# The x units of a decoder's in-projection ordered by halves, with the first half's step sizes beside the second half

## The edit

The x units come by halves: all eight words for the first half of the tokens, then the same eight for the second. Split weights of all eight x words are kept (a second tensor of four slots, `win_split2`, holds words 4 to 7). The small projection of the first half is then complete after eight units; its norm, its transposition and the step-size blocks 0 to 3 are issued among the units of the second half. The loads, the banks of the blocks, the split of the second half's input and GpSimd's order follow from that.

```diff
-UNITS = []
-for _m in range(MD):
-    UNITS += [(_m, 0), (_m, 1)]
+UNITS = [(_m, _h) for _h in range(2) for _m in range(MD)]
...
-SP_AT = 20
+SP_AT = 18
...
+        def word_of(p, e):
+            return win_s2[:, e, p - 4, :] if 4 <= p < MD else win_s[:, e, p % 4, :]
+        def word_used(p):
+            return LAST[p - MD if p < MD + 4 else p - 4] + 1
         def dt_bank(M):
-            return bank[(6, 7, 3, 4, 5)[M % 5]]
+            return bank[(6, 7, 3, 5)[M % 4] if M < MD else (4, 6, 7, 3, 5)[(M - MD) % 5]]
...
@@ loads
-            load(wring[:, 1, :], win[WORD[1]], S.w_in1)
-            for k in range(KD):
-                load(xTh[:, 1, k, :], xT[1, :, k, :], (S.xT_in4, S.xT_in5, S.xT_in6, S.xT_in7)[k])
-            load(wx_sb, wx, S.wx_in)
...
-            for p in range(2, 16):
+            for p in range(1, 16):
+                if p == 4:
+                    load(wx_sb, wx, S.wx_in)
+                    for k in range(KD):
+                        load(xTh[:, 1, k, :], xT[1, :, k, :], (S.xT_in4, S.xT_in5, S.xT_in6, S.xT_in7)[k])
...
@@ TensorE
-            for n in range(SP_AT):
+            for n in range(len(UNITS)):
                 in_proj(n)
...
-            ssm_turn(0)
-            for M in range(first_dt(0)):
-                dt_proj(M)
-            for n in range(SP_AT, len(UNITS)):
-                in_proj(n)
-                if n == SP_AT:
+                if 2 <= n < 2 * MD + 2:
+                    ssm_proj(n - 2)
+                if n == 11:
+                    ssm_turn(0)
+                if n == 12:
+                    for M in range(4):
+                        dt_proj(M)
+                if n == 17:
+                    dt_proj(4)
+                    dt_proj(5)
+                if n in (18, 19):
+                    dt_proj(n - 12)
+                if n == 20:
                     ssm_turn(1)
-                for M in range(first_dt(n - SP_AT), min(first_dt(n - SP_AT + 1), 2 * MD)):
-                    dt_proj(M)
+                if 21 <= n < 2 * MD + 13:
+                    dt_proj(n - 13)
@@ ScalarE
             for n in range(SP_AT):
                 in_out(n)
+                if 1 <= n <= KD:
+                    x_high(1, n - 1)
...
+                if n == 9:
+                    square(0)
+                if n == 11:
+                    turned_ssm(0)
+                if n == 13:
+                    abs_dt(0)
+                    abs_dt(1)
+                if n == 14:
+                    abs_dt(2)
+                    abs_dt(3)
+                    for M in range(4):
+                        exp_dt(M)
+                if n == 17:
+                    square(1)
+            for M in range(4, 2 * MD):
+                if M in (6, 7):
+                    in_out(M + 12)
+                if M == MD:
+                    in_out(20)
+                    turned_ssm(1)
+                if M >= MD:
+                    in_out(M + 13)
+                abs_dt(M)
                 exp_dt(M)
-                if M == 8:
+                if M == MD:
                     ln_dt(0)
                     ln_dt(4)
-            abs_next(2 * MD + 1)
+            in_out(29)
             ln_dt(8)
             ln_dt(12)
+            in_out(30)
+            in_out(31)
             act.wait_ge(S.in_evac, 2 * MD)
             for h in range(2):
-                av(g[:, h * MD + 2:(h + 1) * MD, :], g[:, h * MD + 2:(h + 1) * MD, :], ACT.Silu)
+                av(g[:, h * MD + 1:(h + 1) * MD, :], g[:, h * MD + 1:(h + 1) * MD, :], ACT.Silu)
@@ GpSimd
+            for p in range(MD):
+                rest_in(p)
+                if p >= 4:
+                    k = p - 4
+                    rest_of(xin[:, 1, 1, k, :], xTh[:, 1, k, :], xin[:, 0, 1, k, :], S.xs_hi, KD + k + 1, S.xs_lo1)
             ssm_rstd(0)
-            rest_in(10)
+            for p in range(MD, MD + 3):
+                rest_in(p)
             ssm_rstd(1)
-            for p in range(11, 16):
-                rest_in(p)
-            for M in range(12):
+            rest_in(11)
+            rest_in(12)
+            for M in range(2):
                 step_size(M)
+            rest_in(13)
+            for M in range(2, 5):
+                step_size(M)
+            rest_in(14)
+            step_size(5)
+            rest_in(15)
+            step_size(6)
+            step_size(7)
             step_in(0)
             step_in(1)
             for i in range(2 * MD * GS):
...
-                if e == 0 and k in (2, 4, 6, 8):
-                    step_size(11 + k // 2)
+                if e == 0 and k in (2, 4, 6):
+                    for M in ((8, 9, 10, 11), (12, 13), (14, 15))[k // 2 - 1]:
+                        step_size(M)
@@ VectorE
-            for h in range(2):
-                ssm_stats(h)
-            for h in range(2):
-                ssm_normed(h)
-            turned_rest(0)
-            for M in range(3):
-                relu(M)
-            for M in range(2 * MD):
-                if M == 10:
+            for c in range(2 * MD):
+                convolve(c)
...
+                if c == 9:
+                    ssm_stats(0)
+                if c == 10:
+                    ssm_normed(0)
+                if c == 11:
+                    turned_rest(0)
+                if c in (12, 13):
+                    relu(2 * c - 24)
+                    relu(2 * c - 23)
+                if c in (14, 15):
+                    for M in (2 * c - 28, 2 * c - 27):
+                        one_plus(M)
+                    for M in (2 * c - 28, 2 * c - 27):
+                        rounding(M)
+                    for M in (2 * c - 28, 2 * c - 27):
+                        base(M)
+            relu(4)
+            relu(5)
+            ssm_stats(1)
+            for M in range(4, 2 * MD):
+                if M == 14:
                     dve.wait_ge(S.bc_out, 32)
                 one_plus(M)
-                if M:
+                if M > 4:
                     base(M - 1)
-                if M == 1:
+                rounding(M)
+                if M == 5:
+                    ssm_normed(1)
+                if M == 6:
                     turned_rest(1)
-                if M + 3 < 2 * MD:
-                    relu(M + 3)
-                rounding(M)
+                if M + 2 < 2 * MD:
+                    relu(M + 2)
```

More of the change, by code:

```diff
@@ L52 @@
 WSLOT = {i: p for p, i in enumerate(WORD)}
-UNIT_OF = {u: n for n, u in enumerate(UNITS)}
 GATE_AT = {u: n for n, u in enumerate([u for u in UNITS if u[0] >= MD])}
-SP_AT = 20
+SP_AT = 18
 KVL = 8
@@ L156, in decoder_kernel @@
         with nc.sbuf_tensor("gap3", [P, 48 * KB], F32), nc.sbuf_tensor("win_split", [P, 16 * KB], F32R) as win_split, \
-                nc.sbuf_tensor("gap4", [P, 100 * KB], F32), nc.sbuf_tensor("in_split", [P, 32 * KB], F32R) as in_split:
+                nc.sbuf_tensor("gap4", [P, 48 * KB], F32), nc.sbuf_tensor("win_split2", [P, 16 * KB], F32R) as win_split2, \
+                nc.sbuf_tensor("gap6", [P, 36 * KB], F32), nc.sbuf_tensor("in_split", [P, 32 * KB], F32R) as in_split:
             pass
@@ L191, in decoder_kernel @@
         xin = in_split[:, :].rearrange("p (i h k n) -> p i h k n", i=2, h=2, k=KD)
+        win_s2 = win_split2[:, :].rearrange("p (i s n) -> p i s n", i=2, s=4)
         win_s = win_split[:, :].rearrange("p (i s n) -> p i s n", i=2, s=4)
@@ L224, in decoder_kernel @@
         ssmT = sb("ssmT", [3 * RK, 2, HT], F32R)
-        ssmB = part(20, 2 * HT).rearrange("p (h t) -> p h t", h=2)
+        ssmB = part(28, 2 * HT).rearrange("p (h t) -> p h t", h=2)
         ssmd = part(46, HB * (3 * RK + NS)).rearrange("p (b c) -> p b c", b=HB)
@@ L352, in emptied @@
             if i < MD:
-                return S.conv_done, 2 * i + h + 1
+                return S.conv_done, h * MD + i + 1
             return S.in_evac, GATE_AT[i, h] + 1
-        def first_dt(i):
-            return 3 + 4 * i // 3
         def by_dve(k, c):
@@ L388, in _ @@
                     load(wring[:, 0, :], win[WORD[0]], S.w_in0)
-            load(wring[:, 1, :], win[WORD[1]], S.w_in1)
-            for k in range(KD):
-                load(xTh[:, 1, k, :], xT[1, :, k, :], (S.xT_in4, S.xT_in5, S.xT_in6, S.xT_in7)[k])
-            load(wx_sb, wx, S.wx_in)
-            for i in range(3):
-                load(wdt_sb[i * RK:(i + 1) * RK, :], wdt, S.wx_in)
-            for p in range(2, 16):
+            for p in range(1, 16):
[3 more added lines that the diff above has]
+                        load(xTh[:, 1, k, :], xT[1, :, k, :], (S.xT_in4, S.xT_in5, S.xT_in6, S.xT_in7)[k])
+                    for i in range(3):
+                        load(wdt_sb[i * RK:(i + 1) * RK, :], wdt, S.wx_in)
                 if p >= 4:
@@ L488, in in_proj @@
                         pe.wait_ge(S.xs_lo, k + 1)
-                    if n == 1:
+                    if n == MD:
                         pe.wait_ge(S.xs_lo1, k + 1)
-                    last = mm3(bank[n % 3][:, :], [win_s[:, e, WSLOT[i] % 4, k * P:(k + 1) * P] for e in range(2)],
```

(114 more changed lines are left out.)

4 lines of the change are left out of this document (removed).

## The program it belongs to

```python
proj = hidden_states @ W_in.T                    # 512 -> 2 * 1024
x, gate = (proj[..., :D_IN], proj[..., D_IN:])
xc = conv_b
for j in range(K):                               # K = 4 taps along the tokens
    xc = xc + conv_w[:, j] * xpad[:, j:j + L, :]
x = silu(xc)
ssm = x @ W_x.T
ts, Bm, Cm = rms(ssm[..., :R]), rms(ssm[..., R:R + N]), rms(ssm[..., R + N:])   # R = 32, N = 16
dt = softplus(ts @ W_dt.T + b_dt)
# for every token: state = state * exp(dt * A) + dt * x * Bm;  y = sum(state * Cm)
y = (y + x * D) * silu(gate)
out = y @ W_out.T
```

## Baseline

| | |
|---|---|
| time, median of 3 runs | 1453.95 us (1453.43 to 1455.32) |
| the profiled execution's own time | 1458.55 us |
| its span | 1456.8 us |
| TensorE busy | 1306.5 us, 90% of the span |
| VectorE busy | 926.1 us, 64% |
| ScalarE busy | 739.0 us, 51% |
| GpSimd busy | 645.6 us, 44% |
| mean granted TensorE clock | 0.964 of full speed |

### Profiler output for the unedited kernel

The page is one execution under the profiler, slowest core; times in us unless marked ns, Lnnn a source line. Parts: engine busy times, 40 slices in busy tenths (PEclk is TensorE's granted clock), DMA queues, the critical chain, the costliest instruction groups (busy, mean ns, idle before and its releaser), DMA issues.

```text
span 1456.8 us, 18322 instructions
## 1 busy us (share of the span) xinstructions
PE 1306.5 (90%) x6432; PEld 938.0 (64%) x6432; DVE 926.1 (64%) x1690; ACT 739.0 (51%) x1436; POOL 645.6 (44%) x471
## 2 busy tenths in 40 slices
PE   6996678878789889888999997999999899999996
PEld 4875566666666654443555554678888788787874
DVE  3667688888889875886544444554444465555566
ACT  4458989999888850221232222444444434444441
POOL 2124998888888721212721112443333343233321
PEclk9998799999999999998999997899999999999999
DMA  4101200022000052002000000222122122122110
GB/s 140 37 24 58 116 1 1 1 88 88 1 1 1 1 159 82 15 0 69 26 22 22 1 15 22 80 88 65 66 72 73 44 87 73 58 64 68 51 51 29
DMA packets 29642, 71.46 MB, mean 49 GB/s; under 512 B 3408, under 2 KB 3664, under 8 KB 27632
## 3 DMA queue, kind: packets, MB, share of 16 engines
q1 hardware_dynamic: 29552, 70.30, 14.8%
HBM read 68.12 MB, written 2.16 MB: 48 GB/s over the span
## 4 chain that ended last, share of the span: by engine, by line
PE 65%; DVE 12%; ACT 11%; issue 5%; POOL 5%; DMA 1%; SPq 0%; DVEq 0%; POOLq 0%; ACTq 0%
PE psum L476 9%; PE psum L478 9%; PE psum L477 9%; ACT arena L910 7%; ACT psum L910 4%; PE psum L858 4%; PE psum L728 4%; PE psum L885 4%; PE psum L549 3%; PE psum L722 3%; DVE arena L1577 2%; PE psum L563 2%; PE psum L574 2%; POOL arena L1309 2%; PE psum L639 2%
## 5 line engine op out<-in xcount | busy, mean ns | idle before, releaser
L1577 DVE TENSOR_TENSOR_SCAN arena<-psum,arena 128x512 f32<-128x512 f32 x256 | 298.6, 1209 | 59.7 <-ACT psum L910 57.6
L1309 POOL TENSOR_TENSOR arena<-arena 128x1024 f32<-128x1024 f32 x128 | 300.1, 2365 | 47.5 <-DVE arena L1577 47.1
L1254 POOL TENSOR_TENSOR w_split<-arena,w_split 128x512 fp32r<-128x512 f32 x128 | 168.1, 1330 | 311.6 <-ACT w_split L910 311.5
L549 PE MATMUL psum<-prm,arena 128*128 128x128 f32 x1024 | 168.5, 292 | 76.0 <-DVE arena L1577 43.9
L910 ACT ACTIVATE arena<-psum,ssmC 128x256 f32<-128x256 f32 x480 | 193.0, 512 | 40.1 <-PE psum L549 39.8
L549 PEld LDWEIGHTS psum<-prm,arena 128*128 128x128 f32 x1024 | 116.4, 145 | 144.5 <-DVE arena L1577 67.7
L910 ACT ACTIVATE arena<-psum 128x512 f32<-128x512 f32 (+3 forms) x164 | 92.4, 574 | 196.5 <-PE psum L728 53.7
L910 ACT ACTIVATE arena<-arena 128x512 f32<-128x512 f32 (+2 forms) x86 | 63.2, 738 | 224.0 <-DVE arena L1796 224.0
L910 ACT ACTIVATE psum<-arena,amat 128x508 f32<-128x508 f32 x256 | 173.3, 743 | 0.7 <-DVE arena L1577 0.5
L910 ACT ACTIVATE arena<-psum,prm 128x512 f32<-128x512 f32 (+1 forms) x130 | 90.4, 707 | 146.6 <-PE psum L478 82.1
L563 PE MATMUL psum<-prm,arena 128*128 128x128 f32 x1024 | 138.1, 279 | 0.1
(11 more groups left out here) (225 smaller groups left out, 2427.2 us busy)
## 6 DMA issues: line engine op xcount, KB each, us to landing
arena<-wq SPq DMA_DIRECT2D x64, 256.0 KB, 2.5
arena<-wo SPq DMA_DIRECT2D x64, 256.0 KB, 3.0
arena<-bc_scratch SPq DMA_DIRECT2D x8, 1024.0 KB, 4.7
arena<-win SPq DMA_DIRECT2D x16, 256.0 KB, 2.7
arena<-xT SPq DMA_DIRECT2D x8, 256.0 KB, 6.3
x_tok<-xtok SPq DMA_DIRECT2D x1, 2048.0 KB, 9.3
arena<-wout SPq DMA_DIRECT2D x8, 256.0 KB, 5.8
arena<-ctxtok SPq DMA_DIRECT2D x1, 2048.0 KB, 7.9
```

Source lines behind the costliest of these rows:

```text
L549: last = nc.tensor.transpose(hT[:, c, b % 2, e, :], hst[:, (2 * k + e) % 4, b * L:(b + 1) * L], ident)
L1254: gp.tensor_tensor(out_, whole, hi.bitcast(F32), ALU.subtract).then_inc(done, 1)
L1309: gp.tensor_tensor(bu[:, i % 4, :, :], dtu[:, (2 * j + e) % 4, :].unsqueeze(1).to_broadcast([P, NG, HT]), Brep[:, q * NG:(q + 1) * NG, :], ...
L1577: v.tensor_tensor_scan(hst[:, i % 4, :], dA[:, i % 3, :], bu[:, (k // NG * 2 + e) % 4, k % NG, :], 0.0, ALU.mult, ALU.add).then_inc(S.scan ...
```

## A guess before measuring

Up to the first scan, stages follow one another and end on ScalarE's last sequence, GpSimd's step sizes ending about then. 1453.95 less 12.5 (earlier scans) and 2 (scan) gives near 1439.5; predicted 1440 us, from 1434 to 1449.

## Timing with the edit

The edit saved 1.2% of the run time.

The changed kernel takes 1435.72 us (median of 4 runs, 1434.82 to 1438.35) where the kernel before takes 1453.8 us (1453.43 to 1455.32): a ratio of 0.9877 with a 95% interval from 0.9860 to 0.9894, 18.1 us less. Run again unaltered beside the later experiments it gave 1437.53 us and 0.9883 (0.9864 to 0.9901). The profiled execution took 1434.82 us, with a span of 1433.0 us; TensorE is busy for 1298.1 us (91%), and its mean granted clock is 0.971.

What follows compares the result with a forecast made beforehand.

Steps and rivals of the forecast that it cites:

- VectorE's surplus: In the last x units: VectorE's work beyond a unit's time, counted against the gain, with no size given.
- Four blocks leave VectorE's chain: Step-size chain before the first scan: four blocks moved into VectorE's idle time beside the x units, 9.8 us.
- The norm, about 3 us: Before the step sizes: only the first half's norm precedes them, the second's runs beside blocks; about 3 us, an estimate.
- The start, up to 5 us: First x units: TensorE's 4.9 us wait for the second half's input goes, giving back up to 5 us.
- From the last gate copy to the first decay, 15.5 us: End of the stage before the scans: 14.3 us before, about 15.5 now, with two copies behind the logarithms.
- 2 us in the scan from products made early: In the scan: GpSimd enters with four products made, which may give 2 us.
- The way to the other side: Before the scans: inserted blocks delay convolutions and TensorE starves; scans 3 us later, 1457 us; chance of slower 0.07.
- Words starved behind the logarithms: Last words' splits queue behind step sizes that need a logarithm and starve TensorE; part of the 1457 us case.

## Afterwards

### Why the prediction was right

The forecast was 1440 us, from 1434 to 1449, by a scan that starts 12 to 13 us earlier and 2 us within the scan. Measured were 1435.72 us, a first scan 18.8 us earlier in the profiles (16.5 in a second profile of the changed kernel) and 1.7 us within the scan. The path was right; the time lies near the lower end of the range because gains were put too low and the stretch behind the last gate copy too long. The listed terms also do not add up to the 12 to 13 us: 9.8, 3 and 5 us of gain less 2.6, 4 and 1 us are 10.2, with nothing yet for VectorE's surplus. The 12 to 13 come from the last gate copy, forecast 13.4 us earlier, and the 15.5 us behind it.

**The main cause.** Work that had stood behind the last x unit now runs beside the x units of the second half: the norm of the first half and four step-size blocks. From the copy of the twelfth x unit to the first scan it took 92.3 us before and 80.0 us after. Kernels with parts of the change, one part added after another, give the steps: 93.6 us with the new order of units alone, 91.9 with the logarithms also ahead of the last two copies, 87.0 with the first half's norm also beside the units (and GpSimd's new order), 80.0 with the four blocks there as well. So in the traces the norm is worth 5.0 us and the blocks 6.9, of which up to 2.7 us come from idle time and a longer silu that the kernel without the early blocks brought itself. The start gives 4.2 to 6.6 us more (the twelfth copy came at 60.2 us before, at 53.7 and 56.0 us in the two profiles of the changed kernel). The medians of these kernels (1451.36, 1446.27, 1442.43 and 1437.53 us, the last the changed kernel measured beside the third) fall in the same order, but by steps of 5.1, 3.8 and 4.9 us, so the size of a single step is not sure.

**Four blocks leave VectorE's chain, 9.8 us, less 4 us of waiting and two table loads of 1.3 us.** The step was right, its net of 3.2 us too small. With the blocks put back behind the x units the first scan came 6.9 us later, measured from the same x unit (4.2 to 6.9 for the blocks themselves), and the kernel took 1442.43 us in place of 1437.53. A first kernel of that kind seemed to say 9 to 11 us, but it had a wait of 5.27 us on VectorE that its own order had made. What took the difference from 9.8 was not measured apart; the two more loads (10 in place of 8) and the held-up convolutions are candidates.

**The norm, about 3 us.** In the traces the term was too small: 5.0 us. By the times it is 3.8 us, with intervals that overlap. The kernel before had VectorE busy for only 5.03 us of the 14 between 78 and 92 us, in which ScalarE's square, GpSimd's power, the transposition and its split followed one another for both halves. That waiting, not the length of the norm's own operations, looks like its price; no run takes the two apart.

**The start, up to 5 us.** Right, and it varies: the copy of the twelfth x unit came 6.6 us earlier in one profile of the changed kernel and 4.2 in another. TensorE's wait of 4.9 us for the second half's split input is gone, since the second unit no longer needs it. The clock differs as well: between 14 and 30 us its mean was 0.79 of full speed before, 1.00 and 0.89 in the two profiles after. The order of the loads has no part in it; with the second half's input loaded first as before the time was the same (1437.87 us).

**From the last gate copy to the first decay, 15.5 us.** This is the term that was most mis-sized. The last copies were forecast near 124 us and came at 122.3 (124.7 in the second profile), but the first decay followed 10.6 us behind, not 15.5. The prediction had the two copies behind the logarithms, yet it counted the logarithms' time after the last copy and added 1.2 us for the late copies. In the changed kernel the logarithms run while TensorE still multiplies the last two units. With the logarithms moved behind the copies, the last copy came at 124.86 and the decay at 140.05, 15.2 us, and the kernel took 1442.17 us. The exchange is worth that only together with the shorter chain: in the kernel with the order alone it shortened the stretch by 1.6 us.

**2 us in the scan from products made early.** The size was right (1.7 us in the profiles), the reason was enough but not needed: with GpSimd's old order put back the scan took the same 373.2 us. Earlier logarithms or GpSimd's new order each do it alone.

**The way to the other side.** Convolutions held up by the blocks were there in small: TensorE was busy 18.30 of 20 us between 70 and 90 us, standing 1.70 us for a share of the small projection, and in two kernels the unit behind that wait took 1.6 us longer at a lower clock. Putting the blocks' closing operations behind the last convolution, with ScalarE's last copies moved to VectorE and a later first share of the small projection, took that wait away and gave 1432.24 us. Words starved behind the logarithms did not show: every wait of the changed kernel's unit matmuls but 0.1 us (8.6 in all) is the one for the first word (8.5).

### What to carry to other kernels

Where a serial stretch (a norm, a transposition, a table load) stands between two busy stages, read from the windows view how long the limiting engine idles there: that idle time, and not only the sum of the small operations, is what an order by halves can give back. Here VectorE idled 9.0 of 14 us, and some 5 came back with the norm. When work is moved out of a chain, look anew at what ends last behind it: here the chain came to end before TensorE, and so the logarithms could be hidden behind the last units. And put closing work behind the last operation that feeds another engine, not between two of them; and when taking a change apart, read the trace of the reduced kernel for idle time that the reduction itself has made, and read it again once the kernel is altered: here one of two such waits had stayed.

### What the runs showed of the hardware

Behind a short wait of TensorE the clock fell in some runs for part of the next unit. The waits for the first share and the next such share in the timeline of TensorE, in the changed kernel (first fence) and in the kernel with the logarithms last, whose order at the start is the same:

```profile
20.42 1.10 PE L504 MATMUL psum<-arena 128*128 128x64 f32 x8 [1.58 <-ACT arena L915]
24.18 1.00 PE L504 MATMUL psum<-arena 128*128 128x64 f32 x8
```

```profile
21.46 1.28 PE L504 MATMUL psum<-arena 128*128 128x64 f32 x8 [2.63 <-ACT arena L915]
26.81 1.00 PE L504 MATMUL psum<-arena 128*128 128x64 f32 x8
```

Behind 1.58 us of waiting the next unit took 3.76 us, behind 2.63 us 5.35 us, and the windows from 14 to 30 us show a mean granted clock of 1.00 and of 0.89: part of that unit ran at the lower of the two levels, 1.2 GHz. Waits of 2.21, 2.22, 2.43, 2.96 and 3.04 us at the same share in other runs went the second way, waits of 0.72, 1.46, 1.54 and 2.02 us the first. But the length of the wait does not settle it. At a later share, near 75 us, eight profiles have the same wait of 1.70 us: six took 3.75 to 3.77 us for the next unit, two 5.34. The changed kernel (first fence), and the kernel with VectorE's tail and the later first share:

```profile
74.93 1.10 PE L504 MATMUL psum<-arena 128*128 128x64 f32 x8 [1.70 <-ACT arena L915]
78.70 1.00 PE L504 MATMUL psum<-arena 128*128 128x64 f32 x8
```

```profile
74.09 1.10 PE L504 MATMUL psum<-arena 128*128 128x64 f32 x8 [1.70 <-ACT arena L917]
79.43 1.00 PE L504 MATMUL psum<-arena 128*128 128x64 f32 x8
```

What else decides is not shown. It is a part of the scatter between runs of one kernel: in the two profiles of the changed kernel the twelfth copy comes 2.4 us apart, where the first wait (1.58 and 2.96 us) and the unit behind it (3.76 and 5.34 us) differ by 3.0 us together.

A change of activation table cost ScalarE little more than the load. In the changed kernel's timeline:

```profile
94.33 0.58 ACT L915 ACTIVATE psum<-psum 128x512 f32<-128x512 f32 x1
94.93 1.28 ACT L915 ACT_TABLE_LOAD   x1
96.22 3.72 ACT L915 ACTIVATE arena<-arena 128x2048 f32<-128x2048 f32 x2
```

From the end of the exponential (94.91) to the start of the logarithm 1.31 us passed. The Trainium skill ("ScalarE: Activation LUTs", section "What ACT_TABLE_LOAD costs") gives 1283 ns for the load and about 1.38 us for a drain besides. The load agrees with the trace (1.28 us); the drain does not show in it.
